# A mixture of experts whose slots fetch, finish and scatter their own rows

### What does this kernel compute?

```python
logits = x @ router_w
expert_idx = jnp.argmax(logits, axis=-1)
score = jax.nn.sigmoid(jnp.max(logits, axis=-1))
xs = x * score[:, None]
out = jnp.zeros_like(x)
for e in range(n_experts):
    m = (expert_idx == e)[:, None]
    xe = jnp.where(m, xs, 0.0)
    h = jax.nn.silu(xe @ gate_w[e]) * (xe @ up_w[e])
    out = out + jnp.where(m, h @ down_w[e], 0.0)
shared = jax.nn.silu(x @ shared_gate_w) * (x @ shared_up_w) @ shared_down_w
x = _layernorm(x + out + shared)
```

### What was edited?

Routing's transposed rows stay on chip (`xT_all`), and the shared expert reads them. x comes in chunks of two tiles through a ring of eight, and TensorE transposes it there with no copy. Slots no longer hold x: a small record for each row (token number and score, four floats) is scattered to `slot_meta`, which was first filled with pads. Each slot gathers its rows of x by token number, applies the score after the gate and up products, gathers the shared result plus residual from `base` in DRAM, adds, normalises, and scatters its 128 rows to the result; pad rows have a number outside the result and aren't written. The loops are written out. The first gate product comes ahead of routing's two count products.

```diff
-        rows = sb("rows", [P, NT + NS, D])
+        rows = sb("rows", [P, 2 * RING, D])
+        x_in = [rows[:, k, :] for k in range(RING)]
+        base_in = [rows[:, RING + k, :] for k in range(RING)]
+        xT_all = sb("xT_all", [P, NT, KC, P])
...
         def _(pool):
...
             for t in range(NT):
-                if t >= 2:
-                    pool.wait_ge(scattered[t % 2], 16 * (t // 2))
-                pool.tensor_tensor(scaled_x[:, t % 2, :], rows[:, t, :], score[:, t:t + 1].broadcast_to([P, D]), ALU.mult)\
-                    .then_inc(scaled, 1)
...
-                pool.indirect_dma_start(out=slot_x, out_offset=bass.IndirectOffsetOnAxis(ap=index[:, t:t + 1], axis=0),
-                                        in_=scaled_x[:, t % 2, :], in_offset=None).then_inc(scattered[t % 2], 16)
...
-            pool.dma_start(rows[:, NT:NT + NS, :], slot_x.rearrange("(g p) d -> p g d", p=P)).then_inc(slots_loaded, 16)
-            for k in range(len(CUTS) - 1):
-                pool.wait_ge(y_ready, 1 + NT + CUTS[k + 1])
-                pool.dma_start(slot_y.rearrange("(g p) d -> p g d", p=P)[:, CUTS[k]:CUTS[k + 1], :],
-                               rows[:, NT + CUTS[k]:NT + CUTS[k + 1], :]).then_inc(y_stored, 16)
-            pool.wait_ge(y_stored, 16 * (len(CUTS) - 1))
-            for t in range(NT):
-                pool.indirect_dma_start(out=rows[:, NT + t, :], out_offset=None, in_=slot_y,
-                                        in_offset=bass.IndirectOffsetOnAxis(ap=index[:, t:t + 1], axis=0))\
-                    .then_inc(gathered[t // GROUP], 16)
...
+                pool.indirect_dma_start(out=slot_meta, out_offset=bass.IndirectOffsetOnAxis(ap=index[:, t:t + 1], axis=0),
+                                        in_=meta[:, t, :], in_offset=None).then_inc(scattered, 16)
+            pool.wait_ge(scattered, 16 * NT)
+            pool.dma_start(slots[:, :, :], slot_meta.rearrange("(g p) m -> p g m", p=P)).then_inc(slots_loaded, 16)
+
+            def gather_x(s):
+                if s >= RING:
+                    pool.wait_ge(xT_full, s - RING + 1)
+                pool.indirect_dma_start(out=x_in[s % RING], out_offset=None, in_=src_rows,
+                                        in_offset=bass.IndirectOffsetOnAxis(ap=source_row[:, s:s + 1], axis=0))\
+                    .then_inc(x_gathered[s % RING], 16)
+
+            def gather_base(s):
+                if s >= RING:
+                    pool.wait_ge(y_ready, NT + s - RING + 1)
+                pool.indirect_dma_start(out=base_in[s % RING], out_offset=None, in_=base,
+                                        in_offset=bass.IndirectOffsetOnAxis(ap=source_row[:, s:s + 1], axis=0))\
+                    .then_inc(base_gathered[s % RING], 16)
...
+            for s in range(NS):
+                pool.wait_ge(moved, 2 * s + 2)
+                pool.tensor_tensor(rstd[:, s:s + 1], vareps[:, s:s + 1], core.minus_half[:, 0:1], ALU.pow).then_inc(rstd_ready, 1)
+                if s + RING < NS:
+                    gather_x(s + RING)
+                    gather_base(s + RING)
+                pool.wait_ge(out_ready, s + 1)
+                pool.indirect_dma_start(out=dst_rows, out_offset=bass.IndirectOffsetOnAxis(ap=target_row[:, s:s + 1], axis=0),
+                                        in_=z[:, s % OUT_RING, :], in_offset=None, bounds_check=ALL_ROWS - 1,
+                                        oob_is_err=False).then_inc(stored[s % OUT_RING], 16)
...
         def _(dve):
...
-            def take_x(t, u):
-                dve.tensor_copy(x_in[:, u, :], rows[:, bass.ds(t, 1), :].rearrange("p a d -> p (a d)")
-                                if not isinstance(t, int) else rows[:, t, :]).then_inc(in_ready, 1)
...
+                row = z[:, s % OUT_RING, :]
+                dve.tensor_tensor(row, psum[DOWN + u], base_in[k], ALU.add).then_inc(y_ready, 1)
+                dve.wait_ge(y_ready, t + 1)
+                dve.bn_stats(stats[:, s, :], row).then_inc(z_stats, 1)
+                dve.wait_ge(z_stats, s + 1)
+                dve.bn_aggr(moments[:, s, :], stats[:, s, :]).then_inc(moved, 1)
+                dve.wait_ge(moved, 2 * s + 1)
+                dve.tensor_scalar(vareps[:, s:s + 1], moments[:, s, 1:2], EPS, None, ALU.add).then_inc(moved, 1)
+                dve.wait_ge(rstd_ready, s + 1)
+                dve.tensor_scalar(row, row, moments[:, s, 0:1], rstd[:, s:s + 1], ALU.subtract, ALU.mult).then_inc(out_ready, 1)
...
         def _(pe):
...
+            for t in range(NT + 2):
+                if t < NT:
+                    first_transposes(t)
+                if t >= 2:
+                    first_logits(t - 2)
...
+            for t in range(LAST + 1):
+                u, s = t % 2, t - NT
+                if 0 <= s + 1 < NS:
+                    transpose_x(s + 1)
+                buffer = None
+                if s == 0:
+                    pe.wait_ge(routed, ROUTED)
+                if s >= 0:
+                    needs = [fact(1 + k, s) for k in range(BUFFERS)]
+                    buffer = fact(0, s)
...
+                source = xT_all[:, t] if s < 0 else xT[:, s % 2]
...
+                product(GATE + u, source, buffer, 0, gate_full)
+                if t == 0:
+                    pe.wait_ge(logits_ready, NT)
+                    pe.wait_ge(filled, 10)
+                    pe.wait_ge(routed, 6)
+                    pe.matmul(psum[DOWN][:, 0:P], ones[:, :], chosen_flat, start=True, stop=True).then_inc(counts_full, 1)
+                    pe.matmul(psum[DOWN + 1][:, 0:P], before[:, :], chosen_flat, start=True, stop=True).then_inc(counts_full, 1)
...
+                product(UP + u, source, buffer, 1, up_full)
+                if t >= 1:
+                    down(t - 1, previous)
+                pe.wait_ge(h_ready, t + 1)
```

More of the change, by code:

```diff
@@ L2529 @@
 ROUTER = 96
-AT_ONCE = 4
 BUFFERS = 3
@@ L2533 @@
 COPIES = 48
+META = 4
+RING = 4
+OUT_RING = 3
+IDS_AT = 6
 def mixture_constants():
@@ L2544, in mixture_constants, with mixture_pads, mixture @@
     return np.tile(row[None, :], (P, 1))
-def mixture(core, name, x_src, x_dst, slot_x, slot_y, weights):
+def mixture_pads():
+    import numpy as np
+    pads = np.zeros((NS * P, META), np.float32)
+    pads[:, 0] = ALL_ROWS + np.arange(NS * P)
+    return pads
+def mixture(core, name, x_src, x_dst, base, slot_meta, weights):
     nc, psum = core.nc, core.psum
@@ L2562, in sem, with ring_of @@
             return core.semaphore(f"{name}_{tag}")
-        rows = sb("rows", [P, NT + NS, D])
+        def ring_of(tag, n):
+            return [sem(f"{tag}{k}") for k in range(n)]
         w = sb("w", [P, BUFFERS, 3, KC, D])
@@ L2594, in mixture @@
         expert_end = sb("expert_end", [P, E], mybir.dt.int32)
[L2595 to L2600, removed]
+        slots = sb("slots", [P, NS, META])
+        source_row = sb("source_row", [P, NS], mybir.dt.uint32)
+        target_row = sb("target_row", [P, NS], mybir.dt.uint32)
+        stats = sb("stats", [P, NS, 6])
+        moments = sb("moments", [P, NS, 2])
+        vareps = sb("vareps", [P, NS])
+        rstd = sb("rstd", [P, NS])
+        x_loaded = ring_of("x_loaded", 4)
         router_loaded = sem("router_and_table_loaded")
-        shared_loaded = sem("shared_loaded")
-        expert_loaded = [sem(f"expert_loaded{k}") for k in range(BUFFERS)]
+        pads_stored = sem("pads_stored")
+        shared_loaded = ring_of("shared_loaded", 3)
+        expert_loaded = ring_of("expert_loaded", BUFFERS)
         filled = sem("filled")
-        zeros_stored = sem("zeros_stored")
-        first_in = sem("first_in")
         first_full = sem("first_full")
@@ L2613, in mixture @@
         score_ready = sem("score_ready")
-        scaled = sem("scaled")
-        scattered = [sem(f"scattered{k}") for k in range(2)]
+        scattered = sem("scattered")
         slots_loaded = sem("slots_loaded")
-        in_ready = sem("in_ready")
+        ids_ready = sem("ids_ready")
+        x_gathered = ring_of("x_gathered", RING)
+        shared_x_loaded = ring_of("shared_x_loaded", RING)
+        base_stored = ring_of("base_stored", RING)
+        base_gathered = ring_of("base_gathered", RING)
         xT_full = sem("xT_full")
@@ L2645, in _, with load_chunk, load_shared @@
         def _(sp):
-            for counted in (first_full, logits_full, logits_ready, y_ready, *expert_loaded):
-                sp.sem_inc(counted, 1)
[L2649 to L2655, removed]
+            def load_chunk(k):
+                if k >= len(x_loaded):
+                    sp.wait_ge(first_full, (k - len(x_loaded) + 1) * CHUNK)
+                at = k % len(x_loaded) * CHUNK
+                sp.dma_start(rows[:, at:at + CHUNK, :], src[:, k * CHUNK:(k + 1) * CHUNK, :])\
+                    .then_inc(x_loaded[k % len(x_loaded)], 16)
+            def load_shared(m, key):
+                sp.dma_start(w[:, SHARED, m], weights[key].rearrange("(c p) n -> p c n", p=P)).then_inc(shared_loaded[m], 16)
```

(254 more changed lines are left out.)

91 lines of the change are left out of this document (41 added, 50 removed).

### What did one profiled run look like?

How to read it: one execution, slowest core, us unless ns; L and a number is a source line. 1 busy time by engine, 2 the same in 40 slices (tenths; PEclk the granted TensorE clock), 3 DMA queues, 4 the chain that set the end, 5 groups by cost and what they waited for, 6 DMA issues and landing times. The chain is left out here.

```text
span 3599.1 us, 48594 instructions
## 1 busy us (share of the span) xinstructions
PE 3035.9 (84%) x16338; PEld 2037.3 (57%) x16339; DVE 1701.8 (47%) x3232; ACT 1241.4 (34%) x3220; POOL 601.1 (17%) x647
## 2 busy tenths in 40 slices
PE   6999849888881999999788885999999996999894
PEld 4676513333321777777545554888888885444441
DVE  5666646777752111112166663666666664111113
ACT  2333306555660111111044432655655552111110
POOL 1000031232233000000000001333333332300002
PEclk9999959989985999999899997999999998999997
DMA  1000057656734000000100002111211106201323
GB/s 64 19 23 23 13 127 142 147 121 155 142 83 144 12 13 12 13 13 18 44 13 23 23 18 77 48 48 58 83 59 48 41 30 239 108 0 35 128 93 114
DMA packets 127374, 235.40 MB, mean 65 GB/s; under 512 B 15384, under 2 KB 27928, under 8 KB 127216
## 3 DMA queue, kind: packets, MB, share of 16 engines
q1 hardware_dynamic: 106560, 190.20, 18.8%
q0 software_dynamic: 12528, 32.40, 2.7%
q10 hardware_dynamic: 8128, 10.67, 1.0%
HBM read 161.55 MB, written 71.14 MB: 65 GB/s over the span
## 5 line engine op out<-in xcount | busy, mean ns | idle before, releaser
L1295 DVE TENSOR_REDUCE x_minus_max<-banks 128x2 f32<-128x1024 f32 x256 | 308.5, 1223 | 176.4 <-PE banks L1361 174.9
L1243 ACT ACTIVATE x_probs<-banks 128x512 f32<-128x512 f32 x512 | 272.3, 598 | 135.2 <-PE banks L1379 127.5
L481 ACT ACTIVATE a_probs<-banks,a_minus_max 128x128 f32<-128x128 f32 (+1 forms) x512 | 208.6, 425 | 146.5 <-DVE a_minus_max L564 144.8
L1361 PE MATMUL banks<-x_stacked_k,x_stacked_q 51*128 51x512 f32 x512 | 135.6, 480 | 60.4 <-DVE x_whole L1312 21.2
L1379 PE MATMUL banks<-x_stacked_q,x_stacked_k 53*128 53x512 f32 x512 | 162.4, 534 | 22.2 <-ACT x_probs L1243 18.8
L1379 PEld LDWEIGHTS banks<-x_stacked_q,x_stacked_k 53*128 53x128 f32 x512 | 64.6, 203 | 204.4 <-issue 157.5
L2116 POOL TENSOR_TENSOR x_probs<-x_probs,x_inverse 128x512 f32<-128x512 f32 x128 | 133.1, 1040 | 274.6 <-DVE x_inverse L2325 274.6
L2850 DVE TENSOR_TENSOR m_h<-banks,m_silu 128x512 f32<-128x512 f32 x39 | 27.0, 692 | 318.8 <-PE banks L2966 166.3
L2180 ACT ACTIVATE x_probs<-banks,x_minus_max,x_rroot 128x256 f32<-128x256 f32 x256 | 142.9, 566 | 91.4 <-DVE x_minus_max L2291 91.4
L564 DVE TENSOR_REDUCE a_minus_max<-banks 128x2 f32<-128x512 f32 (+1 forms) x192 | 131.8, 687 | 82.4 <-PE banks L714 62.1
L1688 DVE TENSOR_TENSOR f_hT<-banks,f_silu 128x256 f32<-128x256 f32 (+1 forms) x88 | 37.3, 424 | 280.7 <-ACT f_silu L1614 280.7
(11 more groups left out here) (372 smaller groups left out, 7764.6 us busy)
## 6 DMA issues: line engine op xcount, KB each, us to landing
x_parts_dram<-x_parts SPq DMA_DIRECT2D x16, 1024.0 KB, 6.1
x_x<-x_after SPq DMA_DIRECT2D x24, 512.0 KB, 4.3
x_stacked_k<-x_parts_dram SPq DMA_DIRECT2D x96, 128.0 KB
x_stacked_q<-x_parts_dram SPq DMA_DIRECT2D x96, 128.0 KB
x_after<-a_z SPq DMA_DIRECT2D x16, 512.0 KB, 2.8
x_z<-x_after SPq DMA_DIRECT2D x16, 512.0 KB, 7.3
x_heads_dram<-x_heads_out SPq DMA_DIRECT2D x32, 256.0 KB, 4.6
x_after<-x_z SPq DMA_DIRECT2D x16, 512.0 KB, 3.7
```

The lines of the kernel that those rows point to most:

```text
L481: ins = act.activation(probs[:, n % 3, i * width:(i + 1) * width], psum[uses.bank(use)][:, i * width:(i + 1) * width], ACT.Exp, bias=minus ...
L1243: act.activation(probs[:, n % 8, :], psum[at.bank(f"exp{n}")], ACT.Exp, scale=SCALE)\
L1295: dve.tensor_reduce(minus_max[:, c % 2, h % 4:h % 4 + 2, t], at.pair(use), AX.X, ALU.max, negate=True)\
```

### How fast was the old version?

| what | value |
|---|---|
| time, median of 3 runs | 3600.64 us (3589.04 to 3602.13) |
| the profiled execution: its time, its span | 3600.92 us, 3599.1 us |
| mean granted clock of TensorE, share of full | 0.93 |
| TensorE products (PE), busy | 3035.9 us, 84% |
| VectorE (DVE), busy | 1701.8 us, 47% |
| ScalarE (ACT), busy | 1241.4 us, 34% |
| GpSimd (POOL), busy | 601.1 us, 17% |
| gate, up and down products of the mixture, busy | 145.4, 140.3 and 140.4 us |

### What did the forecast say?

The prediction took TensorE to bound the last stage (595 of 3599 us), with waits before and behind its steps. Savings of 23 + 21 + 11 + 42 = 97 us, trimmed for imperfect overlap, gave 3506 us, range 3484 to 3534.

### Faster or slower?

New time over old: 0.996, so close to no change.

Over 16 runs of each, the changed kernel takes 3583.48 us in the median (3568.25 to 3599.23) and the kernel before 3599.33 us; the ratio is 0.996, with a 95% interval of 0.9945 to 0.9975. So the kernel became faster by 0.4%, 16 us, where 94 us were forecast.

A forecast was written before the change was run, and what follows sets the result against it.

The forecast's parts named there:

- Front: Start of the last stage: first stage ends 13 us earlier, first gate and up products fill the routing wait; 23 us saved.
- Shared steps: Shared expert's steps: transposing x (0.66 us) and the wait for VectorE's copy (0.79) vanish from 15 steps; 21 us saved.
- Slot steps: The 22 slot steps: x transposes stay, the copy's wait goes, part returns as register loads; 0.5 us each, 11 us saved.
- Tail: After the last product: only one tile left to add, normalise and scatter, about 9 us; 42 us saved.
- The new work of a slot: Per slot, some 4 us of GpSimd and 4 us of VectorE, claimed to fit under a step of 11.8 us.
- The way feared for a slower kernel: Slot steps: gathers, power and scatter wait for one another across GpSimd and VectorE; step 17 us, time 3625; slower: chance 0.02.

### Why was the prediction wrong?

**The cause.** The change gained 77 us in the stage's start, the shared steps and the tail, and lost 63 of them in the 22 slot steps (12.80 us each before, 15.69 after), because TensorE's four register loads for a slot (the weight buffer's number and three counts to wait for) were put behind the transposes of x instead of ahead of them. There nothing covers them. With the loads moved ahead and nothing else altered, the changed kernel took 3507.4 us instead of 3583.5, and the step 12.10 us instead of 15.69; in the kernel before, moving its five loads behind made 3714.1 us out of 3599.8. Of the 3.59 us in a step, 2.37 are TensorE idle during the loads, and 1.20 are products at half pace after it: 52 and 26 us over 22 steps.

**Why they don't hide there.** In these traces TensorE's queue ran ahead of the products, but not past an open wait. With the loads ahead of the transposes of x, they ran from 3453.8 to about 3456.3 us, while the down product (from 3452.72) was running. In the changed kernel the transposes' wait for ScalarE's copy of h is an entry of its own on that queue (EVENT_SEMAPHORE, at 3339.2 us), and the first load behind it began at 3339.3, together with the transposes (3339.29). The transposes last 0.63 us, the loads 2.5. The Trainium skill (Perfetto Trace Analysis, Tensor Engine Instruction) has a TensorE instruction pushed into a wait queue, whereupon the sequencer is ready for the next one. The trace agrees for the loads that started while a product was running; for the loads behind the wait that is an entry of its own, the measurement decides, and none of them started before 3339.3 us.

**The clock.** After the 0.77 us wait, the short transposes and 2.3 us of nothing, the granted clock was still 1.00; behind that, with the gate product running, it was 0.50, the level of 1.2 GHz (3343 to 3346 us, in one of the slow steps). Slow gate and up products came in 14 of 22 steps; in 13 of them they cost 1.70 us each, in the first slot 2.5. A gap of 2.23 us made by ScalarE's copies, without any load in it, gave the same in 12 of 22; a gap of 0.37 us gave none, with a granted clock of 1.00 over the slots. The Trainium skill (TensorE: Matmul & The Clock Gate, What's actually happening) says that a gate sets the clock by how busy TensorE has recently been; by that rule, too, it is the idle time that counts and not the register loads, and the runs agree.

The terms of the forecast, one by one:

- *Front (from the stage's start to the second shared gate product), 23 us gained.* Right in the sum: 22.2 us. The loads of x by chunks and transposes with no copy ended the first stage 10.5 us earlier (last router product), where 13 were forecast; the first gate and up products under routing brought the rest.
- *Shared steps, 21 us gained.* The mechanism was right and the size off: 15.8 us. A step fell from 12.26 to 10.74 us, about as reckoned, but the first pair of products ran slow (8.59 us for 16 products, against 7.03 in the next step), the last two steps already transpose the slots' x, and the first slot's loads stand at the end of the stretch (2.79 us idle).
- *Slot steps, 11 us gained.* This is the step that failed. It said that the wait for VectorE's copy of x goes and only part of it comes back as register loads. Measured: 63.4 us lost. That wait, 0.79 us or more in the kernel before, was in fact replaced by one of 0.77 us, for ScalarE's copy of h; and the loads were priced at less than the wait that goes, without asking what they stand behind: they cost 2.37 us of idle time and 1.20 us of half pace a step. With the loads ahead the term is 281.7 - 266.2 = 15.5 us gained. Some 5 us of that are two long steps in the trace of the kernel before (14.66 and 15.77 us, where the others take 11.7 to 12.9), in the second of which gate and up were slow as well.
- *Tail (behind the last product), 42 us gained.* Right in kind: 38.7. What is left behind it takes 12.2 us, not 9.
- *The new work of a slot (two gathers, a scatter, a power, the normalisation) fits under a step of 11.8 us.* Right that it fits: with all of it in place the step is 12.10 us when the loads are ahead. The 11.8 is the shared step's 12.26 less 0.5, while a slot step took 12.80 in the mean. The way feared for a slower kernel, GpSimd and VectorE waiting for each other until a step takes 17 us, did not come; the step grew to 15.69 us for another reason.

So the four terms gave 97 us and the trace 13.3 (22.2 + 15.8 - 63.4 + 38.7), less 1.9 us in the stages ahead. With the loads ahead the measured time, 3507.4 us, is within 2 us of the 3506 forecast. That is partly luck: the four terms of that trace are 21.5, 18.3, 15.5 and 38.7 us, so the sum agrees while its terms miss in both directions.

### What carries over to other kernels?

Here a value that TensorE's queue loads into a register left no idle time while the queue was ahead of the products, and nearly its full 0.65 us behind a wait (four loads left 2.37 us idle, eight 4.97): put such loads behind the last long product and ahead of the next wait, and read in the trace when they start, not only how long they take. Where a diff reorders "free" instructions around a wait, cost them as if they stood in the open. And count a repeated gap of 2 us on TensorE as more than itself: here each microsecond of idle time brought about half a microsecond more in gate and up products (1.20 us for 2.37, 2.60 for 4.97).

### What was unexpected in the hardware?

- One register load on TensorE's queue took 0.65 us in all (0.30 the read, 0.15 the register operations), so four take as long as six products of 0.43 us.
- The half pace came in some steps and not in others, in nearly a regular alternation, with the same gap in each: 14 of 22 steps at 2.37 us, 12 of 22 at 2.23, none at 0.37, all at 4.97. What picks the steps stays open.
- In the kernel before with its loads behind, the gap alternated between 3.3 and mostly 3.9 us. Its loop body holds two steps, so the return of the loop may be the difference; that was not tested.
